# Reordered head and a re-split last group in a graph layer with layer norm

### What is the reference?

```python
# x (32, 256, 128), adj (256, 256), W (2, 128, 128), e (1, E), bias (128,), all float32
h0 = einsum('bnf,fg->bng', x, W[0]);  h1 = einsum('bnf,fg->bng', x, W[1])
m = adj > 0
idx = cumsum(m.reshape(-1)) - 1              # rank of an edge, row by row
A = softmax(where(m, e[0][idx], -9e15), axis=1)
out = einsum('ij,bjg->big', A * eye, h0) + einsum('ij,bjg->big', A * (1 - eye), h1) + bias
result = layernorm(x + out, axis=-1)          # eps 1e-5; indices past E are clamped to the last e
```

### Which lines change?

In the head, `transposes(0)` stands ahead of the count product, `transposes(1)` and `h_products(0)` ahead of the owner products, the three filler matmuls (KEEP) are gone and WARM is 8; every later place between the links holds a group one further on, so that six groups are transposed and five multiplied ahead of the first unit. The fourth group's products go to a bank of their own (`ps_h4`), so the banks of the units rotate in another order. W is loaded on SyncE's queue behind the first x instead of on ScalarE's. The group work is placed in the units by tables. The last group is multiplied at the start of unit 14; its high part and a full copy are written by ScalarE, and its remainder by GpSimd; units 16 and 17 use the remainder as their last operand. GpSimd normalises the last batch of each of the units 12 to 16, by multiply and add with the shift.

```diff
...
         h_lo = sb("h_lo", [P, NQ, T, QB, F], f32r)
+        h_last = sb("h_last", [P, T, GB, F])
         stats = sb("stats", [P, NU, QB, 6])
...
         ps_h3 = ps_o[1][:, :, :].rearrange("p (t b) f -> p t b f", t=T)
+        ps_h4 = ps_o[0][:, :, :].rearrange("p (t b) f -> p t b f", t=T)
         ps_a = ps_o[2][:, :, :].rearrange("p b f -> p (b f)")
...
         h_done, h_hi_ok, h_lo_ok = sem("h_done"), sem("h_hi_ok"), sem("h_lo_ok")
+        h_last_ok, last_lo_ok = sem("h_last_ok"), sem("last_lo_ok")
         biased, z_ready, mixed, summed = sem("biased"), sem("z_ready"), sem("mixed"), sem("summed")
...
         block = ctx.enter_context(nc.Block())
-        WARM = 9
-        T_HEAD, H_HEAD = 5, 4
-        EARLY = 12
-        KEEP = 3
-        LATE = 12
-        BANK = (0, 3, 2, 1)
+        WARM = 8
+        T_HEAD, H_HEAD = 6, 5
+        Z_HEAD = 4
+        T_AT = dict(zip((0, 1, 2, 4, 5, 6, 8, 9, 11, 13), range(T_HEAD, NG)))
+        H_AT = dict(zip((0, 1, 2, 4, 5, 6, 7, 9, 10, 12, 14), range(H_HEAD, NG)))
+        Z_AT = dict(zip((0, 1, 2, 3, 4, 5, 6, 7, 9, 10, 12, 13), range(Z_HEAD, NG)))
+        ADD_AT = {u: (u + 2,) for u in range(8)}
+        ADD_AT.update({8: (10, 11), 9: (12,), 10: (13,), 11: (14, 15)})
+        EARLY = 11
+        LATE = 11
+        BY_POOL = (12, 13, 14, 15, 16)
+        BANK = (3, 2, 0, 1)
+        def on_act(u):
+            return UNITS[u][3] - (u in BY_POOL)
+        def by_pool(u):
+            return sum(v < u for v in BY_POOL)
         def mix_bank(u):
...
         def h_bank(g):
-            if g < H_HEAD:
-                return (ps_h + [ps_h3])[g % 3], g - 2
-            return ps_h[(g + 1) % 2], g - 1
+            if g < 4:
+                return (ps_h + [ps_h3, ps_h4])[g], 0
+            return ps_h[g % 2], g - 3 if g < 6 else g - 1
         @block.sync
...
                 sp.dma_start(xs[:, g], x_v[g]).then_inc(x_in[g], 16)
+                if g == 0:
+                    sp.dma_start(w_sb[:, :, :], W.rearrange("w f g -> f w g")).then_inc(w_in, 16)
             for q in range(NQ - 1):
                 sp.wait_ge(normed_s, T * (q + 1))
+                if by_pool(T * (q + 1)) > 0:
+                    sp.wait_ge(normed_p, by_pool(T * (q + 1)))
                 sp.dma_start(out_v[q], xb[:, q]).then_inc(stored, 16)
...
             sp.wait_ge(normed_s, LAST - 1)
+            sp.wait_ge(normed_p, by_pool(LAST - 1))
             sp.dma_start(out_v[q][:, 0:2], xb[:, q, 0:2, :, :]).then_inc(stored, 16)
             sp.wait_ge(normed_s, LAST)
-            sp.wait_ge(normed_p, 1)
+            sp.wait_ge(normed_p, by_pool(LAST))
             sp.dma_start(out_v[q][:, 2:4, 0], xb[:, q, 2:4, 0, :]).then_inc(stored, 16)
...
                 pool.tensor_tensor(shift[:, u, 0:nb], neg_mean[:, u, 0:nb], rstd[:, u, 0:nb], ALU.mult).then_inc(shift_ok, 1)
-            def normalise(u, b):
+            def normalise(u):
                 q, t, b0, nb = UNITS[u]
-                pool.wait_ge(rstd_ok, u + 1)
-                pool.tensor_scalar(xb[:, q, b0 + b, t, :], xb[:, q, b0 + b, t, :], mv[:, u, b, 0:1],
-                                   rstd[:, u, b:b + 1], ALU.subtract, ALU.mult).then_inc(normed_p, 1)
+                b = nb - 1
+                pool.wait_ge(shift_ok, u + 1)
+                pool.tensor_scalar(xb[:, q, b0 + b, t, :], xb[:, q, b0 + b, t, :], rstd[:, u, b:b + 1],
+                                   shift[:, u, b:b + 1], ALU.mult, ALU.add).then_inc(normed_p, 1)
+            def split_last():
+                q, half = (NG - 1) // 2, 2 * ((NG - 1) % 2)
+                pool.wait_ge(h_hi_ok, NG)
+                pool.wait_ge(h_last_ok, 1)
+                for t in range(T):
+                    ins = pool.tensor_tensor(h_lo[:, q, t, half:half + 2, :], h_last[:, t, :, :],
+                                             h_hi[:, q, t, half:half + 2, :].bitcast(fp32), ALU.subtract)
+                ins.then_inc(last_lo_ok, 1)
             pool.wait_ge(bias_ok, 1)
...
             pool.wait_ge(diag_row_ok, 1)
-            for g in range(H_HEAD):
+            for g in range(Z_HEAD):
                 scale_by_diagonal(g)
             for u in range(NU - 1):
-                if u + 2 < NG:
-                    add_bias(u + 2)
-                if H_HEAD + u < NG:
-                    scale_by_diagonal(H_HEAD + u)
+                for g in ADD_AT.get(u, ()):
+                    add_bias(g)
+                if u in Z_AT:
+                    scale_by_diagonal(Z_AT[u])
+                if u == 13:
+                    split_last()
                 shift_of(u)
-            normalise(LAST - 1, 0)
+                if u == 13:
+                    normalise(12)
+                if u in BY_POOL and u != 12:
+                    normalise(u)
         @block.scalar
...
             act.dma_start(bias_row[:, :], bias.rearrange("(a f) -> a f", a=1)).then_inc(bias_in, 16)
-            act.dma_start(w_sb[:, :, :], W.rearrange("w f g -> f w g")).then_inc(w_in, 16)
             def copy_xt(g):
...
                 act.activation(h_hi[:, q, :, half:half + 2, :], h_bank(g)[0][:, :, :, :], ACT.Copy).then_inc(h_hi_ok, 1)
+            def copy_h_last():
+                act.activation(h_last[:, :, :, :], h_bank(NG - 1)[0][:, :, :, :], ACT.Copy).then_inc(h_last_ok, 1)
             def deviation(u):
...
                                          bias=shift[:, u, b:b + 1], scale=rstd[:, u, b:b + 1])
-                if nb - 1 in bs:
+                if bs[-1] == on_act(u) - 1:
                     ins.then_inc(normed_s, 1)
+            act.wait_ge(mask_ok, 1)
+            act.activation(off_edge[:, :], mask[:, :], ACT.Copy, bias=NEG, scale=-NEG).then_inc(off_edge_ok, 1)
+            copy_xt(0)
             act.wait_ge(params_ps_ok, 3)
...
             act.activation(bias_sb[:, 0, :], ps_e[:, 0:F], ACT.Copy).then_inc(bias_ok, 1)
-            act.wait_ge(mask_ok, 1)
-            act.activation(off_edge[:, :], mask[:, :], ACT.Copy, bias=NEG, scale=-NEG).then_inc(off_edge_ok, 1)
-            copy_xt(0)
             copy_xt(1)
...
             copy_h_hi(1)
+            copy_xt(3)
+            copy_h_hi(2)
             act.wait_ge(max_ok, 1)
...
                                accum_out=rowsum[:, t:t + 1]).then_inc(exp_ok, 1)
-            copy_xt(3)
+            copy_xt(4)
             act.wait_ge(at_ps_ok, 1)
...
             act.activation(diag_row[:, :, :].rearrange("p t n -> p (t n)"), ps_b[:, 0:T * P], ACT.Copy).then_inc(diag_row_ok, 1)
-            copy_h_hi(2)
-            copy_xt(4)
             copy_h_hi(3)
+            copy_xt(5)
+            copy_h_hi(4)
             act.wait_ge(eps_ok, 1)
             act.activation(sqrt_col[:, :], eps_col[:, :], ACT.Sqrt)
-            for u in range(NU):
-                if T_HEAD + u < NG:
-                    copy_xt(T_HEAD + u)
+            for u in range(14):
+                if u in T_AT:
+                    copy_xt(T_AT[u])
                 if 1 <= u <= LATE + 1:
                     deviation(u - 1)
-                if H_HEAD + u < NG:
-                    copy_h_hi(H_HEAD + u)
+                if u in H_AT:
+                    copy_h_hi(H_AT[u])
                 if 1 <= u <= LATE:
-                    normalise(u - 1, range(UNITS[u - 1][3]))
-                if u > LATE + 1:
-                    half = UNITS[u - 2][3] // 2
-                    normalise(u - 2, range(half))
-                    deviation(u - 1)
-                    normalise(u - 2, range(half, 2 * half))
+                    normalise(u - 1, range(on_act(u - 1)))
+            normalise(11, range(2))
+            deviation(12)
+            normalise(11, range(2, 4))
+            copy_h_hi(NG - 1)
+            copy_h_last()
+            deviation(13)
+            normalise(12, range(on_act(12)))
+            deviation(14)
+            normalise(13, range(2))
+            deviation(15)
+            normalise(13, range(2, on_act(13)))
+            normalise(14, range(on_act(14)))
+            deviation(16)
+            normalise(15, range(on_act(15)))
             deviation(LAST)
-            normalise(LAST - 1, range(1, 2))
+            normalise(16, range(on_act(16)))
             q = NQ - 1
...
                 q, t, b0, nb = UNITS[u]
-                pe.wait_ge(h_lo_ok, 2 * q + (b0 + nb) // 2)
-                if u == 3:
-                    pe.wait_ge(h_lo_ok, 3)
+                groups = 2 * q + (b0 + nb) // 2
+                pe.wait_ge(h_lo_ok, min(groups, NG - 1))
+                order = ((at_hi, h_hi), (at_hi, h_lo), (at_lo, h_hi))
+                if groups == NG:
+                    pe.wait_ge(h_hi_ok, NG)
+                    order = ((at_hi, h_hi), (at_lo, h_hi), (at_hi, h_lo))
+                if u == 0:
+                    pe.wait_ge(diag_row_ok, 1)
                 if u >= 4:
...
                 n = 0
-                for a, h in ((at_hi, h_hi), (at_hi, h_lo), (at_lo, h_hi)):
+                for a, h in order:
+                    if groups == NG and h is h_lo:
```

(45 more changed lines are left out.)

### Where does the old version spend its time?

How to read it: one execution, slowest core, us unless ns; L and a number is a source line. 1 busy time by engine, 2 the same in 40 slices (tenths; PEclk the granted TensorE clock), 3 DMA queues, 4 the chain that set the end, 5 groups by cost and what they waited for, 6 DMA issues and landing times.

```text
span 73.9 us, 1478 instructions
## 1 busy us (share of the span) xinstructions
PE 65.6 (89%) x459; PEld 57.6 (78%) x459; DVE 53.2 (72%) x206; ACT 52.6 (71%) x123; POOL 49.8 (67%) x81
## 2 busy tenths in 40 slices
PE   3998999999999999999999999999999999993000
PEld 1365988989898989898989898989999889992000
DVE  1099989580859594959495959595959779996950
ACT  0607449899077888888888888888884957599730
POOL 5302058099999896969696969696968797562340
PEclk9999999999999999999999999999999999999995
DMA  0989999950000006100700070008000700340744
GB/s 9 288 260 360 342 359 347 351 167 9 0 0 0 0 4 226 63 9 0 257 27 0 0 283 6 9 0 284 0 0 4 279 0 0 119 170 0 274 151 142
DMA packets 9307, 8.87 MB, mean 120 GB/s; under 512 B 466, under 2 KB 9172, under 8 KB 9300
## 3 DMA queue, kind: packets, MB, share of 16 engines
q1 hardware_dynamic: 8880, 8.59, 34.5%
q10 hardware_dynamic: 420, 0.20, 0.9%
HBM read 4.59 MB, written 4.19 MB: 119 GB/s over the span
## 4 chain that ended last, share of the span: by engine, by line
PE 69%; DVE 13%; ACT 8%; DMA 4%; issue 2%; POOL 1%; DVEq 0%; POOLq 0%
PE ps_o L357 23%; PE ps_h L341 18%; PE ps_o L366 15%; PE ps_x L331 9%; ACT xb L271 5%; DMA adj_sb<-in_adj_dram 4%; DVE xb L497 3%; DVE stats L504 3%; ACT std L265 2%; DVE count L442 2%; DVE mv L510 1%; PE ps_o L341 1%; PE ps_o L413 1%; DVE rstd L516 1%; DVE h_lo L434 1%
## 5 line engine op out<-in xcount | busy, mean ns | idle before, releaser
L271 ACT ACTIVATE xb<-xb,shift,rstd 128x128 f32<-128x128 f32 x61 | 25.5, 483 | 3.3 <-POOL shift L223 2.1
L206 POOL TENSOR_TENSOR xb<-xs,bias_sb 128x512 f32<-128x512 f32 x16 | 20.6, 1287 | 3.6 <-issue 3.6
L212 POOL TENSOR_TENSOR xt<-xt,diag_row 128x512 f32<-128x512 f32 x16 | 20.4, 1280 | 2.0 <-ACT diag_row L294 2.0
L497 DVE SCALAR_TENSOR_TENSOR xb<-ps_o,rinv,xb 128x512 f32<-128x512 f32 (+1 forms) x18 | 12.3, 682 | 7.3 <-PE ps_o L366 7.2
L366 PE MATMUL ps_o<-w_diff,xt 128*128 128x128 f32 x128 | 17.2, 275 | 0.0
L366 PEld LDWEIGHTS ps_o<-w_diff,xt 128*128 128x128 f32 x128 | 15.9, 192 | 0.2
L341 PE MATMUL ps_h<-w_sb,xt 128*128 128x128 f32 x120 | 15.8, 275 | 0.0
L341 PEld LDWEIGHTS ps_h<-w_sb,xt 128*128 128x128 f32 x120 | 14.8, 192 | 0.2
L504 DVE BATCH_NORM_STATS2 stats<-xb 128x6 f32<-128x128 f32 x64 | 14.0, 279 | 0.0
L255 ACT ACTIVATE xt<-ps_x 128x512 f32<-128x512 f32 x16 | 9.5, 594 | 5.7 <-PE ps_x L331 5.7
L357 PE MATMUL ps_o<-h_hi,at_hi 128*128 128x512 f32 (+1 forms) x36 | 11.9, 411 | 0.0
(11 more groups left out here) (82 smaller groups left out, 52.4 us busy)
## 6 DMA issues: line engine op xcount, KB each, us to landing
xs<-in_x_dram SPq DMA_DIRECT2D x16, 256.0 KB, 6.0
out_dram<-xb SPq DMA_DIRECT2D x7, 512.0 KB, 2.9
adj_sb<-in_adj_dram SPq DMA_DIRECT2D x1, 256.0 KB, 2.8
out_dram<-xb SPq DMA_DIRECT2D x1, 256.0 KB, 2.1
w_sb<-in_L_gnn_W_dram ACTq DMA_DIRECT2D x1, 128.0 KB, 4.5
out_dram<-xb SPq DMA_DIRECT2D x1, 128.0 KB, 1.9
out_dram<-xb ACTq DMA_DIRECT2D x1, 64.0 KB, 1.9
out_dram<-xb SPq DMA_DIRECT2D x1, 64.0 KB, 1.8
```

Source lines behind the costliest of these rows:

```text
L206: pool.tensor_tensor(xb[:, q, half:half + 2, :, :].rearrange("p b t f -> p (b t) f"), xs[:, g, :, :, :].rearrange("p b t f -> p (b t) f"), ...
L212: pool.tensor_tensor(xt[:, g, :, :, :].rearrange("p b t n -> p b (t n)"), xt[:, g, :, :, :].rearrange("p b t n -> p b (t n)"), diag_row[:, ...
L271: ins = act.activation(xb[:, q, b0 + b, t, :], xb[:, q, b0 + b, t, :], ACT.Identity, bias=shift[:, u, b:b + 1], scale=rstd[:, u, b:b + 1])
L497: dve.scalar_tensor_tensor(xb[:, q, b0:b0 + nb, t, :], mix_bank(u)[:, 0:nb, :], rinv[:, t:t + 1], xb[:, q, b0:b0 + nb, t, :], ALU.mult, AL ...
```

### How fast was the old version?

| | |
|---|---|
| time, median of 3 runs | 75.93 us (75.92 to 77.88) |
| the profiled execution | 75.83 us, span 73.9 us |
| granted clock of TensorE, mean | 0.988 |
| TensorE matmuls | 65.6 us busy, 89% of the span |
| VectorE / ScalarE / GpSimd | 53.2 / 52.6 / 49.8 us busy |
| chain that ended last | TensorE 69%, VectorE 13%, ScalarE 8%, DMA 4% |

### What did the forecast say?

The prediction took TensorE to bound the kernel wherever the change acts, as long as the other engines keep up. From 75.9 us it took 1.6 for the head and 0.5 for the tail, giving 73.8 us, range 72.8 to 75.3.

### Faster or slower?

Run time went down by 2.8%.

The changed kernel takes 73.86 us (median of 22 runs; lowest 73.52); its ratio to the kernel before is 0.9719, 95% interval 0.9699 to 0.9738. Of the 75.9 us of before that is 2.1 us less. Some executions of either kernel take about 2 us longer than the rest; the ratio leaves them out, and the profiled execution of the changed kernel (76.03 us) is one of them. In it TensorE's granted clock was 0.57 from 8 to 12 us, between its two levels of 2.4 and 1.2 GHz (TensorE had been busy for 3.28 of the 4 us ahead of that). So times of its head are not compared with those of before, and TensorE's busy time in the table is longer for it; from 12 us to the end of TensorE's work the clock was 1.00.

A forecast was written before the change was run, and what follows sets the result against it.

The forecast's parts named there:

- 1.6 us for the head: Before the first mix: 1.33 us less from group work moved into TensorE's wait, plus about 0.3 us from an earlier owner chain.
- 0.5 us for the tail: Last units: ScalarE gives five batches to GpSimd, VectorE gives up one split; net of GpSimd's added cost, 0.5 us gained.
- The backlog of 2 us: Kernel's end: some 2 us between TensorE's last diagonal products and the last normalisation is backlog on ScalarE and VectorE.
- 1.33 us of filled wait: Ahead of the owner transpose: group 1's transposes (0.44 us) and group 0's products (0.89 us) replace fillers and wait.
- 0.3 us of an earlier owner chain: Head: transposing group 0 ahead of the count product and moving W out of the adjacency's way brings it forward 0.3 us.
- The rival: Tail: five normalisations at 0.81 us, a scaling and the split delay GpSimd's shifts about 2 us: 76.3 us; no separate chance.

### Why was the prediction right in its time and wrong in its sum?

**The time.** 73.8 us was forecast and 73.86 us measured. The two terms of the sum were both off, in opposite directions, so that the hit is luck: 1.6 us for the head and 0.5 us for the tail were forecast. With the new head alone, on the old units and tail, the kernel was 0.5 us faster (ratio 0.9929, 0.9876 to 0.9982), and the other 1.6 us came with the new units and tail (0.9719 / 0.9929 = 0.979). With the new units and tail alone it was 1.2 us faster (0.9843, 0.9739 to 0.9947). The main cause of the gain is therefore in the last units: VectorE and ScalarE no longer end behind TensorE. VectorE's last residual add came 2.00 us after TensorE's end before and comes 0.07 us after it now.

**"TensorE bounds the kernel, so what is taken off its list is worth its whole duration, as long as the other engines keep up."** The condition did not hold at the end. In the profile before, the chain that ended last leaves TensorE for VectorE at 57.95 us; TensorE's last diagonal products began at 66.56 us and VectorE's last normalisation at 71.07. With the new head alone the products began 0.61 us earlier and the normalisation only 0.26. In a trace of the changed kernel with only the load of W put back on ScalarE's queue, the two began at 66.66 and 69.17 us: TensorE ended at the same time as before, and the span was 1.6 us shorter. A page on which TensorE is busy 89% of the span showed this only in that chain: 13% VectorE and 8% ScalarE, most of it in the last 16 us.

**"The tail gains 0.5 us net."** The backlog of 2 us was seen rightly; mis-sized was what the change takes from it, nearly all. In the old units, VectorE's reciprocal of unit u-1 stood ahead of the statistics of unit u, and the deviation for it stood on ScalarE behind up to four normalisations (1.63 us); VectorE waited 0.52 us in one such round before, and with the new head its last add came 2.35 us after TensorE. Three pieces of the change undo this, and they overlap. Measured in one trace each from the first mix to the last normalisation, with the changed head: 55.31 us with the old units; 54.52 with the new order of ScalarE's and VectorE's last work; 54.00 with that and the late group work; 53.81 with the order and GpSimd's five batches; 53.59 with all. So the order gives 0.8 us, either of the others some 0.5 to 0.7 more, and the last of them 0.2 to 0.4. Taking back VectorE's reciprocals alone, with all else there, cost 0.1 us; how the 0.8 us of the order divides between the reciprocals and ScalarE's deviations, put ahead of normalisations, was not tried.

**"The head gives 1.33 us of filled wait and 0.3 us of an earlier owner chain."** The direction was right and the size was not. With the new head alone the first mix started 0.72 us later (15.50 against 14.78 us) with 1.33 us more work done, a net 0.6 us. The place to be filled, three filler matmuls (0.81 us) and a wait (0.28 us) ahead of the owner products, was itself shorter than 1.33 us, and in the new order most of it is gone: the bias and e products, done from 4.57 us in the wait for the count before, now stand behind the count product and kept TensorE until 6.76 us. The second x landed at about the same time, 6.79 us. So the group work ran from 6.84 to 8.22 us, and the owner products came 1.04 us later than before. In two other traces with this head TensorE was free earlier and waited 0.20 and 0.35 us for the second x: the landing is the smaller part of the delay. Putting the same work back behind the owner products, with fillers in its place, moved the first mix from 15.50 to 16.10 us and the time to 74.25 us: 0.4 us, not 1.33, and not clear of noise. For the 0.3 us no row of before was given: VectorE had the owner's one-hot rows 0.18 us earlier (6.94 against 7.12 us), which TensorE could not use. The place of W did nothing to the time that could be measured: with W back on ScalarE's queue the ratio was 0.9723 (0.9650 to 0.9797), and work on the adjacency started at 3.46 us against 3.49.

**The rival (GpSimd becomes the end, 76.3 us)** did not come about in the time. A normalised batch costs GpSimd 0.45 us in its new form, not the 0.81 us that the row of before had, so five cost 2.2 us and not 4.1; that this was what decided it was not tried. Its backlog did come: GpSimd ran the remainder of the last group until 66.97 us, the shift of unit 13 started at 67.24 us, 1.0 us after its reciprocal was done (0.15 us before), and ScalarE waited 0.54 us for it, but the end did not hang on that. TensorE waits 0.28 us for the remainder, which took GpSimd 1.42 us where VectorE takes 0.68 for as many elements. The Trainium skill, "GPSIMD Engine Reference", section 4.1 Engine selection, calls GpSimd about two times slower than VectorE for operations of two inputs and roughly at line rate for one. For the subtraction these rows agree, with a ratio of 2.1. For one normalised batch, an operation of one input tensor, they agree only roughly in the new form (0.45 us against 0.34 on average on VectorE, in the kernel before) and not in the old one (0.81 us).

### What carries over to other kernels?

Read the end of a kernel by itself: compare when the busiest engine does its last work with when the last result is written, and where they differ by more than one unit's chain, look at the order of the small operations (a reciprocal that waits for a deviation that queues behind bulk work): here the end gave 1.6 us, and 1.33 us of work moved into a wait gave 0.5. Before moving work into a wait, compare its length with the wait's, and look up what the new order puts ahead of it and when its input lands. When several remedies act on one backlog, undo each alone and all together: here undoing one cost 0.1 to 0.4 us of the stretch from the first mix to the last normalisation, and all together were 1.7 us.

### What did the runs show that I had not expected?

GpSimd's normalisation of one batch (128x128) took 0.81 us as subtract and multiply with the mean read from the statistics tile, and 0.45 us as multiply and add with the scale and the shift:

```profile
L251 POOL TENSOR_SCALAR xb<-xb,mv,rstd 128x128 f32<-128x128 f32 x1 | 0.8, 811 | 0.0
```

```profile
L255 POOL TENSOR_SCALAR xb<-xb,rstd,shift 128x128 f32<-128x128 f32 x5 | 2.2, 448 | 0.3
```

The first is from the new head on the old units, the second from the changed kernel, both from the groups by line; which of the differences (operands, operations) makes it cheaper was not tried.

With the new head alone, the second x, issued 1.4 us after the adjacency, took 4.64 us to land where the adjacency, of the same 256 KB, took 2.7. With W back on the other queue the second x was issued 0.5 us earlier (1.63 us) and took 5.26 us: it landed no earlier (6.89 against 6.79 us). What sets its landing was not tried.
